# Self attention: the sum of the probabilities, with five of 16 key tiles added by accumulating DMAs

### Which function is being tuned?

```python
def _mha(q, k, v, wq, wk, wv, wo):
    ...
    scores = jnp.einsum('bhqd,bhkd->bhqk', qh, kh) / jnp.sqrt(jnp.float32(dh))
    attn = jax.nn.softmax(scores, axis=-1)
    o = jnp.einsum('bhqk,bhkd->bhqd', attn, vh)
    o = o.transpose(0, 2, 1, 3).reshape(b, lq, -1)
    return o @ wo.T
q = _ln(q, g_sa, b_sa)
q = q + _mha(q, q, q, sa_wq, sa_wk, sa_wv, sa_wo)
...
```

### What was edited?

Of the 16 tiles of a step, tile 15 alone is still summed directly. Tiles 2, 5, 8, 11 and 13 go to a new 1 MB buffer `carried`: the sync engine copies tile 2 into it by DMA, and GpSimd issues four DMAs that add tiles 5, 8, 11 and 13 to it, each after the one before has landed. GpSimd adds the other ten tiles, in nine additions. `sum_added` gets a second round, for `carried`. The copy waits for the sum of the step before. The buffers `q_stack` go from four to three, so `load_q` waits for a later point. The scaling of the output stands after tile 7 in place of 8.

```diff
--- before.py
+++ after.py
@@ -442,14 +442,14 @@
     ROWS = STACK + 2
     STEPS = BATCH * CHUNKS
     ALL_STEPS = STEPS * HEADS // GROUP
-    QBUF, PBUF = 4, 7
+    QBUF, PBUF = 3, 7
     UNITS = TILES * GROUP * CHUNKS
     PER_STEP = UNITS + 1
     UB, SB = 3, 3
     UNIT_BANKS, SCORE_BANKS, O_BANK, L_BANK = 0, UB, UB + SB, UB + SB + 1
 
-    DIRECT = (6, 10, 13, 15)
-    ADDED = [kt for kt in range(KT) if kt not in DIRECT]
+    CARRIED, DIRECT = (2, 5, 8, 11, 13), 15
+    ADDED = [kt for kt in range(KT) if kt not in CARRIED and kt != DIRECT]
     ADDS = len(ADDED) - 1
 
     PAIRS = KT // 2
@@ -458,7 +458,7 @@
     TURN_AT = 6
     EARLY = (PAIRS - TURN_AT) * PER_PAIR
     TURN_LAG = PER_PAIR // 2
-    COPY_AT, SUM_AT, SPLIT_AT, SPREAD_AT, SCALE_AFTER = 1, 1, 2, 4, 8
+    COPY_AT, SUM_AT, SPLIT_AT, SPREAD_AT, SCALE_AFTER = 1, 1, 2, 4, 7
     BLOCKS = DH
     with ExitStack() as ctx:
         def sb(name, shape, dt=F32):
@@ -472,6 +472,7 @@
         vt = [sb(f"v{b}", [P, KT, P]) for b in STREAMS]
         probs = [sb(f"probs{i}", [P, GROUP, CHUNK]) for i in range(PBUF)]
         added = [sb(f"added{i}", [P, GROUP, CHUNK]) for i in range(2)]
+        carried = sb("carried", [P, GROUP, CHUNK])
         o_sb = [sb(f"o{i}", [P, CHUNK]) for i in range(2)]
         lT, inv = sb("lT", [P, CHUNK]), sb("inv", [P, CHUNK])
         row_hi = [sb(f"row_hi{i}", [GROUP, CHUNK], F32R) for i in range(2)]
@@ -491,7 +492,7 @@
         l_done, inv_steps = sem("l_done"), sem("inv_steps")
         o_copied, o_made = sem("o_copied"), sem("o_made")
         o_stored = [sem(f"o_stored{i}") for i in range(2)]
-        ones_made = sem("ones_made")
+        ones_made, copied_in, carried_in = sem("ones_made"), sem("copied_in"), sem("carried_in")
         block = ctx.enter_context(nc.Block())
 
         def place(s):
@@ -529,13 +530,24 @@
 
             for b in STREAMS:
                 pool.memset(kst[b][STACK:ROWS].bitcast(F32), 1.0).then_inc(ones_made, 1)
+            def carry(s, kt):
+                if kt == CARRIED[1]:
+                    pool.wait_ge(copied_in, 16 * (s + 1))
+                else:
+                    pool.wait_ge(carried_in, 16 * ((len(CARRIED) - 1) * s + CARRIED.index(kt) - 1))
+                pool.dma_start(carried[:], probs[(s * KT + kt) % PBUF][:], accum_op=ALU.add).then_inc(carried_in, 16)
+
             for s in range(ALL_STEPS):
                 total = added[s % 2][:]
-                for i, kt in enumerate(ADDED):
-                    if i == 0:
+                for kt in range(1, KT):
+                    g = s * KT + kt
+                    if kt in (CARRIED[0], DIRECT):
                         continue
-                    g = s * KT + kt
                     pool.wait_ge(exped, GROUP * (g + 1))
+                    if kt in CARRIED:
+                        carry(s, kt)
+                        continue
+                    i = ADDED.index(kt)
                     if i == 1:
 
                         past(pool, l_done, s - 1)
@@ -574,6 +586,13 @@
                 sp.dma_start(oT_d[(s // STEPS) * P:(s // STEPS + 1) * P, tokens(s)], o_sb[s % 2][:]).then_inc(
                     o_stored[s % 2], 16)
 
+            def copy_first(s):
+                g = s * KT + CARRIED[0]
+                sp.wait_ge(exped, GROUP * (g + 1))
+
+                past(sp, l_done, s)
+                sp.dma_start(carried[:], probs[g % PBUF][:]).then_inc(copied_in, 16)
+
             load_q(0)
             load_k(0, 0)
             load_q(1)
@@ -589,8 +608,9 @@
                     load_k(it + 1, 0)
                 if s + 2 < ALL_STEPS:
 
-                    past(sp, pv_done, (s - 1) * KT)
+                    past(sp, pv_done, s * KT - 2)
                     load_q(s + 2)
+                copy_first(s)
                 if s > 0:
                     store_o(s - 1)
                 if s + 1 < ALL_STEPS:
@@ -637,20 +657,21 @@
                 for h in range(GROUP):
                     last = pe.matmul(psum[h * DH:(h + 1) * DH, O_BANK, :], vt[b][:, kt, h * DH:(h + 1) * DH],
                                      probs[g % PBUF][:, h, :], start=(kt == 0), stop=(kt == KT - 1))
-                if kt in DIRECT:
-                    if kt == DIRECT[0]:
-
-                        past(pe, inv_steps, 3 * s - 2)
+                if kt == DIRECT:
+
+                    past(pe, inv_steps, 3 * s - 2)
                     for h in range(GROUP):
                         last = pe.matmul(psum[h * DH:(h + 1) * DH, L_BANK, :], ones[:],
-                                         probs[g % PBUF][:, h, :], start=(kt == DIRECT[0]), stop=False)
+                                         probs[g % PBUF][:, h, :], start=True, stop=False)
                 last.then_inc(pv_done, 1)
 
             def sum_added(s):
                 pe.wait_ge(adds, (s + 1) * ADDS)
-                for h in range(GROUP):
-                    last = pe.matmul(psum[h * DH:(h + 1) * DH, L_BANK, :], ones[:], added[s % 2][:, h, :],
-                                     start=False, stop=True)
+                pe.wait_ge(carried_in, 16 * (len(CARRIED) - 1) * (s + 1))
+                for i, part in enumerate((added[s % 2], carried)):
+                    for h in range(GROUP):
+                        last = pe.matmul(psum[h * DH:(h + 1) * DH, L_BANK, :], ones[:], part[:, h, :],
+                                         start=False, stop=(i == 1))
                 last.then_inc(l_done, 1)
 
             for u in range(UNITS):
@@ -703,9 +724,13 @@
                 for kt in range(KT):
                     g = s * KT + kt
                     past(act, pv_done, g - PBUF + 1)
-                    if g >= PBUF and (g - PBUF) % KT in ADDED:
-                        step, which = (g - PBUF) // KT, ADDED.index((g - PBUF) % KT)
-                        act.wait_ge(adds, step * ADDS + max(which, 1))
+                    step, used = divmod(g - PBUF, KT)
+                    if g >= PBUF and used in ADDED:
+                        act.wait_ge(adds, step * ADDS + max(ADDED.index(used), 1))
+                    elif g >= PBUF and used == CARRIED[0]:
+                        act.wait_ge(copied_in, 16 * (step + 1))
+                    elif g >= PBUF and used in CARRIED:
+                        act.wait_ge(carried_in, 16 * ((len(CARRIED) - 1) * step + CARRIED.index(used)))
                     for h in range(GROUP):
                         n = GROUP * g + h
                         act.wait_ge(scored, n + 1)
```

### What does the profiler show before the change?

How to read it: one execution, slowest core, us unless ns; L and a number is a source line. 1 busy time by engine, 2 the same in 40 slices (tenths; PEclk the granted TensorE clock), 3 DMA queues, 4 the chain that set the end, 5 groups by cost and what they waited for, 6 DMA issues and landing times. The chain is left out here.

```text
span 3767.7 us, 53766 instructions
## 1 busy us (share of the span) xinstructions
PE 3536.7 (94%) x21504; PEld 2329.0 (62%) x21504; DVE 2358.2 (63%) x3793; ACT 1733.0 (46%) x3865; POOL 1977.0 (52%) x555
## 2 busy tenths in 40 slices
PE   7997999999999999999999679997999999988997
PEld 6884544444444444444444268885788888866776
DVE  5555877777777777777775257774544333324777
ACT  2110666666666566666666336555211111115665
POOL 0001899999999999999999512222000000002444
PEclk9996999999999999999999789998999999999999
DMA  5654202020020202012000221102200000012211
GB/s 198 220 190 117 62 23 68 21 59 23 15 68 21 68 24 59 21 26 66 12 24 7 73 83 57 68 35 76 79 23 27 35 29 23 12 61 88 68 60 66
DMA packets 115725, 221.96 MB, mean 59 GB/s; under 512 B 5725, under 2 KB 22109, under 8 KB 112402
## 3 DMA queue, kind: packets, MB, share of 16 engines
q1 hardware_dynamic: 110962, 209.59, 18.0%
q10 hardware_dynamic: 4512, 8.91, 0.7%
HBM read 134.08 MB, written 83.89 MB: 58 GB/s over the span
## 5 line engine op out<-in xcount | busy, mean ns | idle before, releaser
L546 POOL TENSOR_TENSOR b_added<-b_added,b_probs 128x2048 f32<-128x2048 f32 x320 | 1466.5, 4583 | 60.9 <-ACT b_probs L712 23.8
L725 DVE TENSOR_REDUCE b_part_max<-b_psum 128x1 f32<-128x512 f32 x2048 | 1253.5, 682 | 388.4 <-PE b_psum L613 383.4
L712 ACT ACTIVATE b_probs<-b_psum 128x512 f32<-128x512 f32 x2048 | 1043.2, 619 | 674.8 <-PE b_psum L628 663.4
L613 PE MATMUL b_psum<-b_k_stack,b_q_stack 96*128 96x512 f32 x2048 | 886.7, 440 | 46.4 <-DMA b_k_stack<-k_hi_scratch 26.9
L628 PE MATMUL b_psum<-b_q_stack,b_k_stack 98*128 98x512 f32 x2048 | 797.2, 408 | 7.0 <-ACT b_probs L712 4.1
L613 PEld LDWEIGHTS b_psum<-b_k_stack,b_q_stack 96*128 96x128 f32 x2048 | 393.9, 192 | 447.9 <-DVE b_part_max L725 192.9
L638 PE MATMUL b_psum<-b_probs,b_v 128*32 128x512 f32 x4096 | 509.2, 604 | 0.0
L628 PEld LDWEIGHTS b_psum<-b_q_stack,b_k_stack 98*128 98x128 f32 x2048 | 387.4, 190 | 166.3 <-ACT b_probs L712 124.3
L1480 ACT ACTIVATE m_relu<-m_psum,m_b 128x512 f32<-128x512 f32 x128 | 88.3, 690 | 543.3 <-PE m_psum L115 537.2
L1393 POOL TENSOR_TENSOR m_rstd<-m_veps,minus_half 128x4 f32<-128x4 f32 x8 | 11.5, 1440 | 565.1 <-DVE m_veps L1508 565.1
L1539 DVE CAST m_hidden_hi<-m_relu 128x512 fp32r<-128x512 f32 x128 | 54.4, 425 | 346.6 <-ACT m_relu L1480 346.6
(11 more groups left out here) (208 smaller groups left out, 5235.6 us busy)
## 6 DMA issues: line engine op xcount, KB each, us to landing
b_q_stack<-q_hi_scratch SPq DMA_DIRECT2D x64, 256.0 KB, 4.4
b_k_stack<-k_hi_scratch SPq DMA_DIRECT2D x16, 1024.0 KB, 13.3
a_xin<-x ACTq DMA_DIRECT2D x8, 1024.0 KB, 9.8
xn_scratch<-a_xn SPq DMA_DIRECT2D x8, 1024.0 KB, 6.3
q_hi_scratch<-a_qThi SPq DMA_DIRECT2D x8, 1024.0 KB, 4.0
q_lo_scratch<-a_qTlo SPq DMA_DIRECT2D x8, 1024.0 KB, 6.2
k_hi_scratch<-a_kThi SPq DMA_DIRECT2D x8, 1024.0 KB, 5.1
k_lo_scratch<-a_kTlo SPq DMA_DIRECT2D x8, 1024.0 KB, 10.8
```

Source lines behind the costliest of these rows:

```text
L546: pool.tensor_tensor(total, first_term, probs[g % PBUF][:], ALU.add).then_inc(adds, 1)
L613: pe.matmul(psum[:, UNIT_BANKS + n % UB, :], qst[s % QBUF][0:STACK, h, t * P:(t + 1) * P], kst[b][0:STACK, h, c * 512:(c + 1) * 512], star ...
L712: act.activation(probs[g % PBUF][:, h, :], psum[:, SCORE_BANKS + n % SB, :], ACT.Exp, scale=SCALE).then_inc(exped, 1)
L725: dve.tensor_reduce(part_max[s % 2][:, u // CHUNKS, u % CHUNKS:u % CHUNKS + 1], psum[:, UNIT_BANKS + n % UB, :], AX.X, ALU.max).then_inc(u ...
```

### How fast was the old version?

| what | before |
|---|---|
| median of 3 runs (lowest to highest) | 3772.98 us (3770.44 to 3776.72) |
| the profiled execution: its own time, its span | 3769.47 us, 3767.7 us |
| busy share of the span: TensorE, VectorE, ScalarE, GpSimd | 94%, 63%, 46%, 52% |
| one step of self attention, as the distance of two stores of `o_sb` (1016.48 to 1070.78 us) | 54.3 us |
| largest group of GpSimd: additions of `probs` (L546) | 1466.5 us, 4583 ns each |
| ScalarE waiting for scores (L712 for L628) | 663.4 us |
| VectorE waiting for units (L725 for L613) | 383.4 us |
| a 1 MB store from SBUF (`k_hi_scratch<-a_kThi`), issue to landing, median | 5.1 us |

### What was predicted before the run?

TensorE was taken to bound self attention's steps, busy 53.75 of 54.50 us. About 59 us gained there, less about 18 us at reloads, left about 41 us: 3732 us predicted, range 3705 to 3815 us.

### Did it help?

Change in run time: -0.15%.

| | before | after |
|---|---|---|
| median of 20 runs (lowest to highest) | 3774.53 us (3768.22 to 3779.90) | 3768.93 us (3761.33 to 3776.16) |
| ratio, 95% interval | | 0.9985 (0.9978 to 0.9992) |
| the profiled execution's span | 3767.7 us | 3767.1 us |
| an ordinary step of self attention | 54.3 us | 52.6 us |
| four steps, one with a reload of keys and values (from one to the next, 821.99 to 1039.25 us before, 813.92 to 1030.41 us after) | 217.3 us | 216.5 us |

The kernel became 5.6 us faster, 0.15%, where 41 us were forecast. At the end of self attention the two traces stand 8.5 us apart (issue of the last store of `o_sb`: 2124.70 us before, 2116.19 us after).

What follows compares the result with a forecast made beforehand.

Steps and rivals of the forecast that it cites:

- TensorE bounds the step, and two rounds over ones fewer give about 59 us: Self attention: TensorE busy 53.75 of 54.50 us; three rounds for five save 2.1 us a step, at most 66 us.
- GpSimd has about 10 us a step free, enough for the issues and some waiting: GpSimd in self attention: 42.5 us of additions and scaling in a 52.5 us step, leaving room for four DMAs.
- An adding DMA takes 8 to 10 us, and up to 11 us with its issue the chain fits the step: Chain through the one buffer: copy 5.1 us, sum and signal about 2 us, then four adding DMAs in a row.
- The strongest way to the other side: Chain of 59 us sets each step, 4.7 us more, 150 us in all, near 3923 us; slower by over 0.2%: 0.29.
- Seven steps with a reload cost 2 to 3 us each, 18 us in all: Copy queues behind key and value loads; GpSimd waits some 10 us at tile 5, about 18 us lost in all.
- the order in the queue: Sync engine's queue: in seven steps the copy stands behind key and value loads, whose successor's issue held it 15.4 us.

### Why was the prediction wrong?

The main cause: every fourth step reloads 4 MB of keys and values, and this burst meets the chain of transfers through the one buffer. It took 48 us of the gain in six steps: without the reloads the kernel measured 3721.08 us in place of 3768.93, and with the same loads spread over four steps, each piece behind the copy of tile 2, 3720.71 us. The last step's chain, which nothing overlaps, took about 4 us more.

- **TensorE bounds the step, and two rounds over ones fewer give about 59 us: right.** With all the transfers and their waits taken out, the kernel measured 3711.51 us, 63 us below the one before (3774.18), and a step took 52.6 us in place of 54.3.
- **GpSimd has about 10 us a step free, enough for the issues and some waiting: right.** Ordinary steps of the changed kernel take 52.6 us, as they do with the transfers taken out.
- **An adding DMA takes 8 to 10 us, and up to 11 us with its issue the chain fits the step: right in its verdict.** It was 7.2 us, under that estimate, with 0.88 us for the issue. The strongest way to the other side, 12 us for each and 3923 us, did not come near.
- **Seven steps with a reload cost 2 to 3 us each, 18 us in all: the step that failed.** There are six such steps, as the first of the seven groups of loads is issued before the first exp, and they cost 48 us, 8 us each. The wait of GpSimd at tile 5 had been put at 10 us and measured 11.3 to 13.1. But the price was taken from GpSimd's slack alone. ScalarE also needs the buffer of tile 2 back for tile 9, seven tiles later, and in one of the six steps waited 4.77 us for the copy, and TensorE 4.63 us behind it. When TensorE worked again there, its granted clock was 0.50, the lower level of 1.2 GHz, for at least 2 us. Against the kernel without reloads, TensorE waited 26.0 us more for ScalarE (30.1 against 4.1 us), and was busy 12.3 us longer with the same 20992 matmuls (3496.8 against 3484.5 us).
- **The prediction saw the order in the queue but not the sharing.** With the copy put ahead of the loads only 25 of the 48 us came back (3744.11 us). The adding DMA of tile 5, issued by GpSimd into another queue, then ran beside the 4 MB and needed 18.9 us in place of 7.2.
- **The end of the stage was left out of the sum.** In the last step TensorE waited 7.42 us for the last adding DMA; with the transfers taken out it waited 1.58 us there, for GpSimd's additions. The stage's end costs less than these waits suggest: from the issue of the last store but two to that of the last there are 80.0 us in the changed kernel (2036.20 to 2116.19) and 75.6 us with the transfers taken out (1990.27 to 2065.91), 4.4 us more.

The sum at the last store of self attention, by the traces: 58.8 us gained without transfers, less 4.9 us with the transfers but no reloads (mostly the chain at the end), less 45.4 us with the reloads, leaves the 8.5 us by which the changed kernel is ahead there; the medians of whole runs say 5.6 us.

Which half of the reload's price is the order and which the sharing is settled only roughly, since the two overlap in time. The Trainium skill's page "DMA: Bandwidth & Descriptors" (section "Queues, rings and completion order") says that each DMA engine takes packets in turn from the queue rows it has work for. The 18.9 us of the adding DMA beside the loads agree with that. It also says, under "Rules for kernel authors", that spreading transfers over several issuing engines brings no bandwidth, as all use the same 16 DMA engines; that GpSimd's queue was no shelter from the sync engine's loads agrees as well.

### What carries over to other kernels?

When a chain of dependent transfers is put into a loop, price it in the iteration with the heaviest other traffic, not in the mean one, and look at every reader and every next writer of its buffers, not only at the engine that waits first. A prefetch that was free because nobody waited becomes a cost once something urgent shares its queue or its engines. Cut it into pieces and spread them before judging the chain: here that turned a gain of 0.15% into one of 1.4%.

### What did the runs show of the hardware?

- A DMA that adds 1 MB of float32 from one SBUF buffer into another took 7.2 us, against 4.7 us for the plain copy of the same size (medians in the changed kernel, those beside reloads among them).
- The issue on GpSimd showed as 0.87 us, and the next addition started 0.62 us after its begin. Additions took 4.71 us on the mean with transfers about, and 4.58 us without.
- Behind four loads of 1 MB the sync engine's queue held whatever issue came next: the load of queries for 16.35 us, the copy for 11.44 us where it came next. The hold ended at nearly the same time after the first load (18.4 and 19.7 us), so the copy whose issue began 11 us earlier landed only about 2.5 us sooner.
- TensorE stood idle for 4.63 us at a granted clock of 1.00. When it worked again the clock was 0.50 in the stretches 1058 to 1059 and 1059 to 1060 us, 0.67 in the next and 1.00 from 1061 us on, and two rounds of `weigh` took 2.92 us in place of 1.92.
- A DMA of 1 MB that adds one SBUF buffer into another, issued by GpSimd beside 4 MB of loads on the sync engine's queue, took 18.9 us in place of 7.2.
